# Routers that normalise rows in place, and the expert of each tile by a comparison and one product

## The diff under test

`ybuf` is gone: ScalarE writes each normalised tile straight to `k.y`, without waiting for a buffer, and the copies to `k.y` go. GpSimd and VectorE only add to `k.x`, where there is something to add. The loops over tiles are written out. The statistics come ahead of the copy of the transposed router weights. The expert of each tile was found on one partition by a comparison of every tile with every expert's end; now each partition stands for a tile, one comparison of 128 partitions by E and a reduction count the ends passed, and a product with the identity turns the counts into a row, that is clamped later.

```diff
-        ends = running[0:1, 0:chunks * buckets].rearrange("p (c b) -> p c b", b=buckets)
-        link(nc.vector.tensor_tensor(ends, k.count[0:1, 0:chunks].unsqueeze(2).to_broadcast([1, chunks, buckets]),
-                                     end[0:1, 0:buckets].unsqueeze(1).to_broadcast([1, chunks, buckets]), ALU.is_ge))
-        link(nc.vector.tensor_reduce(k.id_f[0:1, 0:chunks], ends, AX_X, ALU.add))
-        link(nc.vector.tensor_scalar(ids, k.id_f[0:1, 0:chunks], float(buckets - 1), None, ALU.min))
+        link(nc.vector.tensor_scalar(off, end, k.lane[:], None, ALU.is_le))
+        nc.vector.tensor_reduce(k.id_f[:], off, AX_X, ALU.add).then_inc(k.passed, 1)
 
     @block.tensor
     def _(pe):
         pe.wait_ge(counted, 1)
         nc.tensor.matmul(psum[:, 0, 0:buckets], k.before[:], cnt, start=True, stop=True)
         nc.tensor.matmul(psum[:, 1, 0:buckets], k.ones[:], cnt, start=True, stop=True).then_inc(offset, 1)
+        pe.wait_ge(k.passed, 1)
+        nc.tensor.matmul(k.rt_psum[0:1, 0, 0:chunks], k.id_f[:], k.ident[:, 0:chunks], start=True, stop=True)\
+            .then_inc(k.spelled, 1)
...
-def keep_even(nc, k, pool, ybuf, prepared, kept, residual=None):
-
-    def step(j, u, i, first):
-        pool.wait_ge(prepared, 2 * j + 1)
-        if residual is not None:
-            to = k.x[:, bass.ds(2 * j, 1), :].rearrange("p a f -> p (a f)")
-            nc.gpsimd.tensor_tensor(to, to, residual(0), ALU.add)
-        nc.gpsimd.tensor_copy(k.y[:, bass.ds(2 * j, 1), :].rearrange("p a f -> p (a f)"), ybuf[:, 0, :])\
-            .then_inc(kept, 1)
-    over(pool, TILES - TILES // 2, 1, step)
-
-
-def keep_odd(nc, k, dve, c, ybuf, prepared, kept, residual=None):
+def add_even(nc, k, pool, prepared, residual):
+
+    for c in range(0, TILES, 2):
+        pool.wait_ge(prepared, c + 1)
+        nc.gpsimd.tensor_tensor(k.x[:, c, :], k.x[:, c, :], residual(c), ALU.add)
+
+
+def add_odd(nc, k, dve, c, prepared, residual):
 
     dve.wait_ge(prepared, c + 1)
-    if residual is not None:
-        to = k.x[:, bass.ds(c, 1), :].rearrange("p a f -> p (a f)")
-        nc.vector.tensor_tensor(to, to, residual(1), ALU.add)
-    nc.vector.tensor_scalar(k.y[:, bass.ds(c, 1), :].rearrange("p a f -> p (a f)"), ybuf[:, 1, :], 1.0, None,
-                            ALU.mult).then_inc(kept, 1)
+    nc.vector.tensor_tensor(k.x[:, c, :], k.x[:, c, :], residual(c), ALU.add)
...
-        ybuf, yt = sb("ybuf", [P, 2, D]), sb("yt", [P, 2, D])
+        yt = sb("yt", [P, 2, D])
...
-        k.sort_psum, rt_psum = bank("sort_psum", [P, 2, 64]), bank("rt_psum", [P, KD, 64])
+        k.sort_psum, rt_psum = bank("sort_psum", [P, 2, 64]), bank("rt_psum", [P, KD, 80])
+        k.rt_psum = rt_psum
...
                 for t in range(0, TILES, AHEAD):
-                    sp.wait_ge(kept[0], (t + AHEAD + 1) // 2)
-                    sp.wait_ge(kept[1], (t + AHEAD) // 2)
+                    sp.wait_ge(s["prepared"], t + AHEAD)
...
-
-                def step(c, u, i, first):
-                    if not first:
-                        act.wait_ge(s["turned"], c - 1)
-                        act.wait_ge(kept[u], i)
-                    nc.scalar.activation(ybuf[:, u, :], k.x[:, bass.ds(c, 1), :].rearrange("p a f -> p (a f)"),
-                                         ACT.Identity, bias=one(k.ln_shift, c), scale=one(k.ln_scale, c))\
-                        .then_inc(s["prepared"], 1)
-                over(act, TILES, 2, step)
+                for c in range(TILES):
+                    nc.scalar.activation(k.y[:, c, :], k.x[:, c, :], ACT.Identity, bias=one(k.ln_shift, c),
+                                         scale=one(k.ln_scale, c)).then_inc(s["prepared"], 1)
                 if mode != "none":
                     act.wait_ge(s["exp_asked"], 1)
                     used = probs[:, :, 0:E + K if mode == "softmax_all" else K]
                     nc.scalar.activation(used, used, ACT.Exp).then_inc(s["exp_done"], 1)
 
-            @block.gpsimd
-            def _(pool):
-                pool.wait_ge(s["in"], 16 * n_in)
-                keep_even(nc, k, pool, ybuf, s["prepared"], kept[0], add)
+            if add is not None:
+                @block.gpsimd
+                def _(pool):
+                    pool.wait_ge(s["in"], 16 * n_in)
+                    add_even(nc, k, pool, s["prepared"], add)
...
-                    pe.wait_ge(s["rt"], 1)
-
-                def turn(c, u, first):
+
+                def turn(c):
                     pe.wait_ge(s["prepared"], c + 1)
-                    if not first:
+                    if c >= 2:
                         pe.wait_ge(s["turned_sb"], c - 1)
                     for b in range(KD):
-                        mm = nc.tensor.transpose(turn_psum[:, u, b * P:(b + 1) * P], ybuf[:, u, b * P:(b + 1) * P],
+                        mm = nc.tensor.transpose(turn_psum[:, c % 2, b * P:(b + 1) * P], k.y[:, c, b * P:(b + 1) * P],
                                                  k.ident[:])
                     mm.then_inc(s["turned"], 1)
 
-                def step(c, u, i, first):
-                    if not (isinstance(c, int) and c == TILES - 1):
-                        turn(c + 1, 1 - u, first and u == 0)
+                turn(0)
+                if router_by_expert:
+                    pe.wait_ge(s["rt"], 1)
+                for c in range(TILES):
+                    if c + 1 < TILES:
+                        turn(c + 1)
                     pe.wait_ge(s["turned_sb"], c + 1)
-                    if not first:
+                    if c >= 2:
                         pe.wait_ge(s["biased"], c - 1)
                     for b in range(KD):
-                        mm = nc.tensor.matmul(out_psum[:, u, 0:E], yt[:, u, b * P:(b + 1) * P], rt[:, b, :],
+                        mm = nc.tensor.matmul(out_psum[:, c % 2, 0:E], yt[:, c % 2, b * P:(b + 1) * P], rt[:, b, :],
                                               start=(b == 0), stop=(b == KD - 1))
                     mm.then_inc(s["scored"], 1)
-                turn(0, 0, True)
-                over(pe, TILES, 2, step, last_apart=True)
 
             @block.vector
             def _(dve):
                 link = Chain(dve, s["link"])
+                ln_stats(nc, k, dve, link, k.x, done=s["stats"], counted=True)
                 if router_by_expert:
                     dve.wait_ge(s["rt_turned"], 1)
                     nc.vector.tensor_copy(rt[:], rt_psum[:, :, 0:E]).then_inc(s["rt"], 1)
-                ln_stats(nc, k, dve, link, k.x, done=s["stats"], counted=True)
                 if bias is not None:
                     dve.wait_ge(s["in"], 16 * n_in)
 
-                def ahead(c, u):
+                def ahead(c):
                     dve.wait_ge(s["turned"], c + 1)
-                    if not isinstance(c, int) or c >= 2:
+                    if c >= 2:
                         dve.wait_ge(s["scored"], c - 1)
-                    nc.vector.tensor_copy(yt[:, u, :], turn_psum[:, u, 0:D]).then_inc(s["turned_sb"], 1)
-                    if u:
-                        keep_odd(nc, k, dve, c, ybuf, s["prepared"], kept[1], add)
-
-                def step(c, u, i, first):
-                    if not (isinstance(c, int) and c == TILES - 1):
-                        ahead(c + 1, 1 - u)
+                    nc.vector.tensor_copy(yt[:, c % 2, :], turn_psum[:, c % 2, 0:D]).then_inc(s["turned_sb"], 1)
+                    if c % 2 and add is not None:
+                        add_odd(nc, k, dve, c, s["prepared"], add)
+                ahead(0)
+                for c in range(TILES):
+                    if c + 1 < TILES:
+                        ahead(c + 1)
                     dve.wait_ge(s["scored"], c + 1)
-                    lg = logits[:, bass.ds(c, 1), :].rearrange("p a e -> p (a e)")
                     if bias is None:
-                        nc.vector.tensor_scalar(lg, out_psum[:, u, 0:E], 0.0, None, ALU.add).then_inc(s["biased"], 1)
+                        nc.vector.tensor_scalar(logits[:, c, :], out_psum[:, c % 2, 0:E], 0.0, None, ALU.add)\
+                            .then_inc(s["biased"], 1)
                     else:
-                        nc.vector.tensor_tensor(lg, out_psum[:, u, 0:E], bias_row[:], ALU.add).then_inc(s["biased"], 1)
-                ahead(0, 0)
-                over(dve, TILES, 2, step, last_apart=True)
+                        nc.vector.tensor_tensor(logits[:, c, :], out_psum[:, c % 2, 0:E], bias_row[:], ALU.add)\
+                            .then_inc(s["biased"], 1)
                 dve.wait_ge(s["biased"], TILES)
...
+                dve.wait_ge(k.spelled, 1)
+                link(nc.vector.tensor_scalar(k.slot_expert[0:1, 0:m.tiles], rt_psum[0:1, 0, 0:m.tiles], float(E - 1), None, ALU.min))
...
                 serve_root(nc, k, act)
                 act.wait_ge(s["stats"], 1)
 
-                def step(c, u, i, first):
-                    if not first:
-                        act.wait_ge(s["turned"], c - 1)
```

(39 more changed lines are left out.)

## The computation

```
_layernorm(x):  (x - mean(x)) / sqrt(var(x) + 1e-05)
router:   logits = tokens @ router_w.T (+ router_b);  top-k of softmax(logits)   # k = 2, 1, 2
expert:   y = f(tokens @ w1[e] + b1[e]) @ w2[e] + b2[e]
pooled:   logits = mean(tokens over nodes) @ Wr + br;  two experts for every node
```

## Where the time went without the edit

| what | value |
|---|---|
| time, median of 3 runs (lowest to highest) | 3566.38 us (3564.7 to 3569.49) |
| profiled execution, its time and its span | 3567.58 us, 3565.8 us |
| mean granted TensorE clock | 0.887 of full speed |
| busy: PE, DVE, ACT, POOL | 2712.5, 1485.9, 942.7, 1754.1 us |
| last mixture's router: first normalised tile begins, last logits begin | 3135.23, 3172.95 us |
| second mixture: vector engine begins its statistics; first load issued | 2022.40; 2018.06 us |
| first mixture: the same | 1235.97; 1234.00 us |
| reduction behind the comparison (line 191), x3 | 0.618, 1.226, 2.008 us |
| pooled router: first tile normalised; last copy of a transpose; mean's reduction | 2544.87; 2586.99; 2587.44 us for 6.66 us |

### Its profile

One profiled execution on the slowest core, in us unless ns is written; L12 is line 12 of the kernel. 1 busy time (PEld: TensorE's weight loads), 2 busy tenths in 40 slices (PEclk: granted clock), 3 DMA queues, 4 the chain that ended last, 5 costly groups with the idle time before them and its releaser, 6 DMA issues. The chain is left out here.

```text
span 3565.8 us, 46177 instructions
## 1 busy us (share of the span) xinstructions
PE 2712.5 (76%) x14258; PEld 1641.8 (46%) x14259; DVE 1485.9 (42%) x4804; ACT 942.7 (26%) x2265; POOL 1754.1 (49%) x1321
## 2 busy tenths in 40 slices
PE   2344468987899848499899849699679799957991
PEld 1122223434344447355454525344379455547881
DVE  8899943333445553533410253510334200061116
ACT  3899920000333312321100101200134200022223
POOL 2888878880684027787188026486100300014545
PEclk9999999998899859799999855599789899958995
DMA  7888887756999436554244134544000444218994
GB/s 271 282 285 285 285 268 207 203 148 212 334 362 327 145 108 208 180 120 83 71 87 84 31 120 140 156 82 80 7 27 0 136 127 128 80 39 295 341 319 136
DMA packets 444099, 605.91 MB, mean 170 GB/s; under 512 B 167007, under 2 KB 346337, under 8 KB 433940
## 3 DMA queue, kind: packets, MB, share of 16 engines
q1 hardware_dynamic: 287828, 532.66, 42.9%
q0 software_dynamic: 130896, 50.61, 11.6%
q10 hardware_dynamic: 25200, 20.49, 1.7%
HBM read 423.29 MB, written 180.32 MB: 169 GB/s over the span
## 5 line engine op out<-in xcount | busy, mean ns | idle before, releaser
L564 POOL DMA_INDIRECT table_t<-sums,index_from x392 | 639.5, 1631 | 227.5 <-issue 118.5
L564 POOL DMA_INDIRECT table_pairs<-sums,index_to x392 | 609.6, 1555 | 190.4 <-issue 118.5
L881 PE MATMUL sum_psum<-abuf,y 128*128 128x512 f32 (+1 forms) x1400 | 567.1, 565 | 72.9 <-DMA abuf<-table_pairs 51.7
L1189 PE MATMUL sum_psum<-abuf,pieces 128*128 128x512 f16 (+1 forms) x3150 | 616.3, 354 | 5.7 <-DVE pieces L1234 5.7
L881 PEld LDWEIGHTS sum_psum<-abuf,y 128*128 128x128 f32 x1400 | 253.8, 193 | 375.3 <-issue 298.8
L1189 PEld LDWEIGHTS sum_psum<-abuf,pieces 128*128 128x128 bf16 x3150 | 277.9, 98 | 313.6 <-issue 7.4
L881 PE MATMUL sum_psum<-abuf,acc 128*128 128x512 f32 (+1 forms) x700 | 286.3, 568 | 3.4 <-DMA abuf<-table_pairs 3.2
L1749 POOL DMA_INDIRECT results<-m_x_yo,land_i x178 | 175.5, 986 | 212.9 <-DVE m_x_yo L1864 143.1
L1813 PE MATMUL m_x_hp<-m_x_xt,m_x_wa 128*128 128x128 f32 (+1 forms) x1720 | 256.2, 301 | 28.2 <-DMA m_x_wb<-in_L_ffn_w_dram 7.7
L1799 PE MATMUL m_x_yp<-m_x_wb,m_x_h 128*128 128x256 f32 (+2 forms) x860 | 251.9, 426 | 15.1 <-ACT m_x_h L1842 13.8
L1842 ACT ACTIVATE m_x_h<-m_x_hp,m_x_b1t 128x128 f32<-128x128 f32 (+1 forms) x430 | 130.3, 367 | 481.8 <-PE m_x_hp L1813 474.5
(11 more groups left out here) (427 smaller groups left out, 3602.3 us busy)
## 6 DMA issues: line engine op xcount, KB each, us to landing
abuf<-table_pairs SPq DMA_DIRECT2D x300, 512.0 KB, 8.2
table_pairs<-zero SPq DMA_DIRECT2D x50, 1600.0 KB, 5.4
abuf<-table_counts SPq DMA_DIRECT2D x90, 640.0 KB, 4.4
table_t<-zero SPq DMA_DIRECT2D x25, 1600.0 KB
abuf<-table_t SPq DMA_DIRECT2D x150, 256.0 KB, 2.6
m_x_wa<-in_L_ffn_w_dram SPq DMA_DIRECT2D x65, 512.0 KB, 5.0
m_x_wb<-in_L_ffn_w_dram SPq DMA_DIRECT2D x65, 512.0 KB, 6.6
table_counts<-peeled ACTq DMA_DIRECT2D x150, 128.0 KB, 8.0
```

The source lines that it names most:

```text
L564: nc.gpsimd.indirect_dma_start(table[:, :], bass.IndirectOffsetOnAxis(ap=index[:, g, j:j + 1], axis=0), k.sums[:, g, j, 0:width], None, co ...
L881: mm = nc.tensor.matmul(k.sum_psum[:, b % 2, f, 0:n], h[:, c, f * P:(f + 1) * P], operand(i % ring, c - q * QUART, n), start=(c == 0), sto ...
L1189: mm = nc.tensor.matmul(k.sum_psum[:, b % 2, f, 0:n], pieces[:, v, c, f * P:(f + 1) * P], k.abuf[:, i % RING_HALF, c - g * AHEAD, 0:n], st ...
```

## Expected

The prediction took the kernel to be bound, where changed, by chains of small work, nothing else running while a router scores; 13 + 0.5 + 6 + 6.5 + 22 = 48 us less gave 3518.5 us, between 3506 and 3537.

## Timing with the edit

Change in run time: -1.5%.

The kernel after takes 3513.82 us (median of 8 runs, 3506.85 to 3517.06), the kernel before in the same comparison 3566.05 us (8 runs): a ratio of 0.985 with a 95% interval of 0.9839 to 0.986, or 52.2 us less.

What follows compares the result with a forecast made beforehand.

Steps and rivals of the forecast that it cites:

- Pooled stage, forecast 22 us: Pooled stage: without the 13.59 us copy beside GpSimd's addition, transposes and mean come sooner; 21 to 25 us back, 22 taken.
- the small scaling behind the reduction: Pooled stage: scaling behind the 6.66 us mean, near 2569, may still wait for GpSimd's addition, ending near 2573.
- The way to a slower kernel that was named: Pooled stage: GpSimd blocks the mean's reduction; together with instruction-fetch stalls, near 3575 us; chance of slower 0.02.
- Loops of the two routers with an addition, forecast 6.5 us each: Routers with residual or beta: 22 looped tiles fall from 1.495 to TensorE's 1.17 us, 6.5 us in each.
- The reason given: Routers with residual or beta: ScalarE waits in each pair for the vector engine's copy into y; 2.99 us a pair.
- two tiles ahead of the loop at 1.17 us: Routers with residual or beta: two peeled tiles followed at 1.17 us, cited beside the looped pair's 2.99 us.
- Order of the statistics and the sort, forecast 6 and 6.5 us: Routers: statistics run during the transpose wait, 4 us in the second, about 2 in the first; shorter expert-of-tile comparison and reduction, 6.5.
- The forecast sum of 12.5 us: Routers: 6 us for the statistics' order plus 6.5 us for finding each tile's expert.
- The rival: Four routers: fetching unrolled instructions stalls more than it gains; with the mean's reduction blocked, near 3575 us; chance of slower 0.02.

## Afterwards

### Why the prediction was right

The forecast was 3518.5 us between 3506 and 3537, and 3513.82 us were measured. The main cause of the 52.2 us is that rows are normalised where they stay, so that the copies of the normalised tiles, and the waits for their buffer, are gone. With the two smaller parts of the change undone and only the normalising in place kept, with its loops written out, the kernel took 3526.84 us, 38.2 us under the 3565.03 us of the kernel before beside it; the loops written out alone, with the copies kept, gave 7.6 us. How the time comes back differs by stage.

- **Pooled stage, forecast 22 us.** The step was: the vector engine's last copy into y took 13.59 us because GpSimd's 13.65 us addition ran beside it; that copy goes, and the transposes end some 25 us sooner. The stage gave 21.8 us in the trace, and changed alone it took the kernel from 3565.03 to 3541.61 us. From the stage's first load the transposes ended after 24.2 us instead of 49.6. That the addition was the culprit, not the copy, was shown by moving the addition alone: when it waited for the mean, the copy fell to 0.28 us, but a scaling of 1x8 values took 13.13 us instead and the time stayed, at 3563.93 us; when it waited for the choice of experts, so that it ran where TensorE is the slower one, the time fell from 3563.97 to 3551.9 us. So of the 22 us some 12 are this stall, and the rest is the loop without copies, which runs at 1.27 us a pair of tiles instead of 2.40. The split is an estimate: it sets a change of the kernel before beside the trace of the kernel after.

  In these runs the place of the operands tells what is held, and the size does not. A copy and two scalings from SBUF to SBUF waited, the smallest of them of eight numbers, and so did an addition of two SBUF operands (7.30 us); a reduction of 6250 values a partition took 6.66 us with and without the addition, and what read one operand from PSUM passed. The forecast let the small scaling behind the reduction wait for the end of the addition, some 4 us; it did, for 2.44 us. The way to a slower kernel that was named, a reduction blocked as the copy was, did not come.

  The Trainium skill ("SBUF — State Buffer", section "Who interferes with whom") says that GpSimd shares a pair of SBUF ports with the vector engine. By that section, copies and scalings of the vector engine can enter a mode that uses both port pairs, and then whoever issued first has the shared pair for its whole instruction while the other is blocked; a vector instruction with two SBUF inputs contends with a GpSimd instruction that reads SBUF, and on this chip a reduction never contends. The traces agree in the cases read here: 13.59, 13.13, 2.44 and 7.30 us held, 6.66 and 0.15 us not.

- **Loops of the two routers with an addition, forecast 6.5 us each.** From the first normalised tile to the last logits the last router gave 37.72 - 30.95 = 6.8 us, and the first router, with the two smaller parts of the change undone, took 72.7 us instead of 79.6, 6.9 us less. The reason given, a pair bound by ScalarE's wait for the copy into y, is the right one, though its support was thin: two tiles ahead of the loop at 1.17 us had the same buffer and the same copies, so they could as well have spoken for the loop itself as the cost. The runs decide it. Loops written out with the copies kept ran a pair at 2.67 us, with ScalarE still idle 1.58 us for a copy, and brought 7.6 us over the whole kernel; copies gone with the hardware loops back on three engines, TensorE's alone written out, took 3515.23 us, 48.7 us under the kernel before beside it, where the full change gave 52.2. The intervals of the two ratios overlap (0.9845 to 0.9878 and 0.9839 to 0.986), and the four changed stages differ by 0.7 us in the traces (255.2 and 254.5 us). So a loop round cost 0.32 us where engines waited for one another's copies, and on those three engines next to nothing once TensorE had the longer work. Half of the 0.63 us that a pair gained could thus be had by writing out the loops and keeping the copies; all of it came with the copies gone, whether those three engines looped or not. What a loop on TensorE would cost with rows in place stays open.

- **Order of the statistics and the sort, forecast 6 and 6.5 us.** With both undone the kernel took 3526.84 us, 13.0 us more than the 3513.82 us with them, which come from another comparison; the last router alone lost 2.8 us by the sort. In the second router the statistics begin 4.25 us earlier against the load that opens the stage. Against their own comparisons the two kernels gain 38.2 and 52.2 us, which makes 14.0. The forecast sum of 12.5 us was right within that spread. The second router, which has no addition and lost no wait of its loop (its logits follow every 1.17 to 1.18 us after and took little more before), has nearly all of its 8.6 us from these two: 8.2 us of them went again when both were undone.

- **The rival: straight code has to be fetched and stalls the routers.** It did not show. The page of the profile counts 91 instead of 87 packets of one instruction queue and 89 instead of 88 of the other. In the second router the steps between logits take 1.17 or 1.18 us and the last one 0.89; in the last router two tiles come 0.13 and 0.35 us late, and the tile behind each makes it up. The loops written out alone made the kernel 7.6 us faster, not slower. The pooled stage's 25 tiles take ScalarE 12.39 us in one piece.

- **What was not forecast.** The four stages gave 49.9 us where 48 were summed. The profiled execution also shows 6.6 us less in the last mixture's experts, where nothing was changed. The traces do not show that this is a gain of the change: over the eight profiled executions of this study that stretch took 346.0 to 352.6 us, 346.7 us among them with the pooled stage alone changed and 351.6 us with the loops alone written out. What makes it vary stays open: TensorE's longest wait there for an expert's weights was 6.2 us before and 5.9 us after.

### What to carry to other kernels

A GpSimd addition over a whole tensor, 13.65 us here, can hold up the vector engine for as long as it runs. Before it is placed, look at which vector instructions will stand beside it: here a copy, scalings and a two-operand addition within SBUF were held to its end, even for eight numbers, while a reduction and instructions that read from PSUM passed. Put it beside a stretch in which TensorE is the slower one.

Where engines share a ring of small buffers, the copy that frees a buffer is part of the cycle. If the result has a home of its own, write it there at once, and see from the idle times whether the loop or the copy was the cost before writing loops out.

### What the runs showed of the hardware that was not expected

A stall of this kind is recorded as a long instruction, not as idle time: 13.13 us for 1x8 values, where the same instruction took 0.22 us in the next round. A wait that moves the long instruction can leave the time as it was and only change the victim, as 3563.93 against 3565.03 us shows. And a round of a hardware loop of two tiles cost about 0.3 us in each of the two kinds of stage (2.99 to 2.67 us, 2.40 to 2.10 us) as long as the copies into y were in the cycle; with the copies gone and TensorE's loop written out it cost 0.1 us in the pooled stage (1.38 against 1.27 us) and nothing that shows in a router (1.17 us a tile either way).
